# Last self attention: pieces of maxima and scores alternate over three pairs of banks, then the values

### Which function is being tuned?

```python
def _L3_attn_ref(x, ...):
    ...
    q = jnp.concatenate([q_c_norm, q_r], axis=-1)
    ...
    k = jnp.concatenate([k_c_norm, k_r], axis=-1)
    scores = jnp.einsum('bhqd,bhkd->bhqk', q, k) * scale
    causal = jnp.triu(jnp.full((t, t), -jnp.inf, dtype=scores.dtype), k=1)
    attn = jax.nn.softmax(scores + causal, axis=-1)
    ctx = jnp.einsum('bhqk,bhkd->bhqd', attn, v_c)
    out = jnp.einsum('bhtd,od->bhto', ctx, W_O)
    return out.transpose(0, 2, 1, 3).reshape(b, t, d)
```

### Which lines change?

In the first seven iterations the order on TensorE within a slot changes. Before: first scores of the next slot, both pieces of maxima, values, second scores. After: first piece, first scores, second piece, second scores, values. The turn of the bank pairs follows the new order. The last iteration has no pieces and keeps its order: both scores, then the values. VectorE, ScalarE and GpSimd keep their orders; no instruction is added or removed.

```diff
         for n, (it, s) in enumerate(every):
-            if n + 1 < len(every):
-                pair_of["s", n + 1, 0] = next(turning)
-            for p in maxima_in(it, s):
-                pair_of["m", *p] = next(turning)
-            if n + 1 < len(every):
-                pair_of["s", n + 1, 1] = next(turning)
+            for pr in range(2):
+                for p in maxima_in(it, s)[pr:pr + 1]:
+                    pair_of["m", *p] = next(turning)
+                if n + 1 < len(every):
+                    pair_of["s", n + 1, pr] = next(turning)
...
                     beside = maxima_in(it, s)
-                    if n + 1 < len(every):
-                        scores(n + 1, 0)
-                        if it == NI - 1:
-                            scores(n + 1, 1)
-                    for p in beside:
-                        maxima(*p)
+                    for pr in range(2):
+                        for p in beside[pr:pr + 1]:
+                            maxima(*p)
+                        if n + 1 < len(every):
+                            scores(n + 1, pr)
                     values(n)
-                    if n + 1 < len(every) and it < NI - 1:
-                        scores(n + 1, 1)
                     for o in others_in(it, s):
                         other(*o)
```

### Where does the old version spend its time?

The page is one execution under the profiler, slowest core; times in us unless marked ns, Lnnn a source line. Parts: engine busy times, 40 slices in busy tenths (PEclk is TensorE's granted clock), DMA queues, the critical chain, the costliest instruction groups (busy, mean ns, idle before and its releaser), DMA issues. The chain is left out here.

```text
span 3186.1 us, 49434 instructions
## 1 busy us (share of the span) xinstructions
PE 2869.2 (90%) x18742; PEld 1952.6 (61%) x18742; DVE 1948.6 (61%) x3120; ACT 1457.5 (46%) x2409; POOL 1213.5 (38%) x1003
## 2 busy tenths in 40 slices
PE   7879999999999989999998697799788789899877
PEld 6745555555555538878885465799666456444455
DVE  6656676766666754224226775555546768777676
ACT  4324444444444444333323264577432644455664
POOL 0136666666666650000004441466233422222232
PEclk9979999999999989999999897899899899799989
DMA  3000000000000002111100004677400000000010
GB/s 99 17 1 1 1 1 1 1 1 1 1 1 1 1 16 60 47 40 50 51 21 32 22 1 133 207 197 199 138 1 2 19 11 1 2 1 1 1 34 27
DMA packets 108692, 115.06 MB, mean 36 GB/s; under 512 B 13875, under 2 KB 93773, under 8 KB 108461
## 3 DMA queue, kind: packets, MB, share of 16 engines
q1 hardware_dynamic: 94733, 98.18, 9.8%
q0 software_dynamic: 7488, 9.48, 1.6%
q10 hardware_dynamic: 6240, 4.26, 0.4%
HBM read 101.34 MB, written 11.47 MB: 35 GB/s over the span
## 5 line engine op out<-in xcount | busy, mean ns | idle before, releaser
L839 POOL TENSOR_TENSOR ws<-ws 128x512 f32<-128x512 f32 (+1 forms) x448 | 570.7, 1297 | 206.7 <-ACT ws L965 206.6
L1023 DVE TENSOR_REDUCE mxa<-ps 128x1 f32<-128x512 f32 x512 | 329.5, 685 | 289.3 <-PE ps L885 289.1
L965 ACT ACTIVATE ws<-ps 128x512 f32<-128x512 f32 x512 | 277.8, 594 | 278.6 <-PE ps L860 254.0
L873 PE MATMUL ps<-ws,v 128*64 128x512 f32 (+1 forms) x1152 | 311.6, 619 | 0.0
L1222 POOL TENSOR_TENSOR x<-x,ys 128x256 f32<-128x256 f32 x16 | 11.8, 738 | 506.5 <-DVE ys L1433 506.5
L3791 ACT ACTIVATE pT<-ps 128x1024 f32<-128x1024 f32 (+1 forms) x192 | 150.0, 812 | 104.6 <-PE ps L3706 104.4
L3804 DVE TENSOR_REDUCE mx<-ps 128x2 f32<-128x1024 f32 (+1 forms) x192 | 175.4, 953 | 35.3 <-PE ps L3692 29.9
L1877 POOL TENSOR_TENSOR e<-e,sm 128x1232 f32<-128x1232 f32 x48 | 107.9, 2247 | 173.3 <-DVE sm L2147 173.3
L2607 DVE TENSOR_TENSOR w_lo<-w2a,w_hi 128x2048 fp32r<-128x2048 f32 x39 | 89.4, 2293 | 101.1 <-ACT w_hi L2494 101.1
L2406 PE MATMUL ps<-xT,w1r 128*128 128x128 f32 x1248 | 148.0, 278 | 0.0
L2406 PEld LDWEIGHTS ps<-xT,w1r 128*128 128x128 f32 x1248 | 144.8, 195 | 0.0
(11 more groups left out here) (545 smaller groups left out, 7371.1 us busy)
## 6 DMA issues: line engine op xcount, KB each, us to landing
w1r<-in_f_w SPq DMA_DIRECT2D x39, 1024.0 KB, 5.3
w_raw<-in_c_h SPq DMA_DIRECT2D x32, 512.0 KB, 3.7
w2a<-in_f_w SPq DMA_DIRECT2D x8, 1024.0 KB, 13.1
w_raw<-in_c_w SPq DMA_DIRECT2D x32, 128.0 KB, 2.3
x<-in_x SPq DMA_DIRECT2D x1, 2048.0 KB, 8.4
moe_rows<-rowbuf ACTq DMA_DIRECT2D x4, 512.0 KB, 8.4
moe_acc<-x ACTq DMA_DIRECT2D x1, 2048.0 KB, 8.0
x<-moe_acc SPq DMA_DIRECT2D x4, 512.0 KB, 5.5
```

The costliest lines, as they stand in the source:

```text
L839: pool.tensor_tensor(now[0:r, :], now[0:r, :], pf[0:r, n % RING, a, :], ALU.add).then_inc(added.sem, 1)
L873: ins = pe.matmul(g.bk(3)[SIDE[a], :], v[0:r, u // 2 % 2, t, u % 2 * P + a * HD:u % 2 * P + (a + 1) * HD], pf[0:r, n % RING, a, :], start= ...
L965: act.activation(pf[0:r, n % RING, a, :], g.bk(bk.bank[f"s{n}_{a}"])[0:r, :], ACT.Exp, bias=bias)\
L1023: dve.tensor_reduce(mxa[:, q % 2, half, a, j:j + 1], g.bk(4 + a), AXX, ALU.max).then_inc(bk.release(f"m{q}_{i}_{a}"), 1)
```

### How long did it take before?

| | |
|---|---|
| median of 3 runs | 3188.6 us (3185.04 to 3190.85) |
| the profiled execution: its own time | 3187.78 us |
| the profiled execution: span | 3186.1 us |
| mean granted TensorE clock | 0.945 |
| TensorE matmul busy (PE) | 2869.2 us, 90% |
| VectorE busy (DVE) | 1948.6 us, 61% |
| ScalarE busy (ACT) | 1457.5 us, 46% |
| L3804 reductions of the pieces, 192 on DVE | 175.4 us, mean 953 ns; 35.3 us idle before them |
| L3791 exponentials, 192 on ACT | 150.0 us, mean 812 ns; 104.6 us idle before them |

### What was predicted before the run?

The prediction took TensorE to bound the stretch. Waits of second scores and unhidden side work make about 37 us per iteration from 33, some 4 more; seven iterations make 28 us: 3216 us, between 3199 and 3231.

### Faster or slower?

New time over old: 1.0106, so slower.

The changed kernel takes 3221.98 us (median of 4 runs, 3219.88 to 3224.26), beside 3187.52 us for the kernel before on the same chip: the ratio is 1.0106, 95% interval [1.0093, 1.012], so it is slower by 34.5 us. The profiled execution took its 3218.2 us of span at a mean granted clock of 0.945, as before.

What follows compares the result with a forecast made beforehand.

Steps and rivals of the forecast that it cites:

- What bounds the stretch: In the changed iterations TensorE is the bound, busy 30.2 of 33 us; about 3 us idle is the most to win.
- The wait: Second scores wait for the reduction of their own slot's first piece, 1.66 us from that piece's start.
- The size of the loop: Full-width slot without side work: 1.66 us to second scores, scores 0.3, values 0.99, together 2.95, against 3.0 before.
- The stall: TensorE idle ahead of second scores: about 0.65 us in a full-width slot without a diagonal.
- The narrow slots: TensorE stalls some 0.5 us in a full-width slot with a diagonal and little in the narrow slots.
- The side work: In six of twelve slots side work no longer hides; a turn of the negated maxima adds 0.6 us.
- the addition: A turn's addition on VectorE ends 1.38 us after it starts; the reduction could start at 1.08: another 0.3 us.
- The sum: The slots added by width: about 37 us per iteration, some 4 us more; seven iterations make 28 us.
- The base of 33 us: Length of one iteration of twelve slots in the kernel before: 33 us.
- the likeliest case of 3216: Whole kernel: 3216 us predicted, with a chance of 0.86 for slower.

### Why was the prediction right, and which terms were off?

The main cause of the 34.5 us: the second scores moved to within one reduction of their own slot's first piece of maxima, whose bank pair they take over. The values, 0.99 us of TensorE's work that had stood ahead of the second scores, now stand behind them, so TensorE waits with nothing to fill the gap. The side work (turns and output projections) kept its place at the end of the slot, but it no longer runs inside a wait, so it lengthens the round. The runs show it from several sides. With the values put back ahead of the second scores the kernel took 3183.77 us, level with the kernel before. With reductions of 128 columns in place of up to 512 it took 3167.9 us, and TensorE's idle time per iteration fell from 7.7 to 1.7 us. With the side work moved into the wait it took 3192.58 us.

**What bounds the stretch.** The prediction said TensorE, with about 3 us idle per iteration to win at most. TensorE was busy 31.0 of 33.84 us, so 2.8 us were idle. With the short reductions the new order left 1.7 us idle per iteration, so a gain was there, but it needs faster readers. In the changed kernel a gap of 0.86 to 1.02 us stands in front of the second scores in each of three successive full-width slots. The Trainium skill, in "Perfetto Trace Analysis", section "Optimization Strategy", says that the same gap repeated on an engine that should be saturated can mean too little PSUM for the next tile. The trace agrees so far that the gap is a wait for a bank pair; but the number of pairs had not changed, and with the values back in between, the same three pairs left 3.9 us of such waits in place of 50.6.

**The wait.** The prediction named the second scores behind the reduction of the slot's own first piece. TensorE's waits of scores for reductions before matmuls came to 50.6 us, and those ahead of pieces fell from 21.3 to about 2 us (12.0 for reductions and 9.3 for exponentials before, 1.8 and 0.2 after).

**The size of the loop: a step that was mis-sized.** Forecast for a full-width slot without side work: 1.66 us from first piece to second scores, 0.3 for scores, 0.99 for the values, 2.95 together. Measured: 0.54 to the start of the reduction, 1.18, then 0.10 to the scores, 0.43 for the scores and 0.99 for the values, 3.24 together. The forecast took its 0.43 us to the reduction from a row in which an addition on VectorE ended just as the reduction started, so it was no clean measure of the piece. It also halved groups of four matmuls: 0.33 us for a pair of scores, where a pair takes 0.50 us behind the values or a wait and 0.39 or 0.40 right behind another pair. The stall was forecast as 0.65 us and measured as 0.86 to 1.03. The forecast took 1.0 us for the work in between, though its halves add up to 1.1; that it came near the measured 0.96 us was luck.

**The narrow slots: a wait that was put near nothing.** The forecast had some 0.5 us of stall in a full-width diagonal slot and little in the narrow ones. Of the 7.5 us that TensorE's matmuls waited for reductions in one iteration, 3.9 were in the four full-width slots without a diagonal, 1.1 in the two full-width diagonal ones (0.40 and 0.73) and 2.45 in the six narrow ones. Slots with pieces of 384 and 256 columns had 0.52 to 0.58 us each, as in front of these second scores:

```profile
2846.51 0.39 PE L3705 MATMUL ps<-qT,kT 64*128 64x256 f32 x2 [0.58 <-DVE mx L3800]
...
2877.45 0.39 PE L3705 MATMUL ps<-qT,kT 64*128 64x256 f32 x2 [0.55 <-DVE mx L3800]
```

**The side work.** The forecast added 0.6 us for a turn and 0.3 for the addition on VectorE. The turn added 0.59 (3.83 less 3.24). The addition put the reduction 0.71 in place of 0.54 us behind the piece, which is 0.17 and not 0.3: behind an addition the reduction started 1.30 us after the turn did and not 1.38, and without one it would be 1.13 and not 1.08. That side work no longer hides was the larger part. In the kernel before, a full-width round took 3.04 us from values to values, with a turn or without one; in the changed kernel it took 3.25 without side work and 4.00 with a turn and an addition. The six rounds of an iteration that hold side work grew by 4.26 us, the six others by 0.58. With the side work placed inside the wait, an iteration gives back 4.00 of 4.83 us.

**The sum.** Forecast some 4 us per iteration and 28 us in all; measured 4.83 us (33.84 to 38.67), seven times 33.8 us. The base of 33 us was read from a window that was not quite one iteration. The time of 3221.98 us lies in the range of 3199 to 3231, 6 us over the likeliest case of 3216. Part of that nearness is errors that offset each other: the loop and the narrow waits were put too low, the addition too high.

**The two halves.** The change has two halves: pieces and scores alternate, and the second scores stand ahead of the values. The alternation alone changed an iteration by -0.26 us, the early second scores alone by +1.85 (3202.31 us), and both by +4.83, so most of the loss comes from the two together. With early scores alone, the pair is emptied by ScalarE. Full-width slots then took 3.04 us, and 3.63 with a turn, as the addition on VectorE is not in that loop; with both it was 3.24, and 3.83 to 4.00. Into the first diagonal slot behind the full-width ones it was, from values to values, 2.72 us with early scores alone and 3.32 with both; there the exponential is that of the next, narrower block, while the reduction also waits for the mask. Of the 3.24 us by which both together cost more than the sum of the halves, 2.3 us lie in the six rounds with side work and 1.0 in the six others.

### What carries over to other kernels?

When buffers turn over in a ring, count the work between a fill and the fill that takes over its buffer, and hold it against the reader's latency from the fill's start (here 1.82 us: 0.54 to start, 1.18 to read, 0.10 to be seen). The longest independent piece of work, and any side work, belong inside that distance; behind it they lengthen the loop, here by the full 0.99 us of the values and 0.59 us of a turn. Narrow tiles belong in this count too, as the work in between shrinks with the reader's: pieces of 384 and 256 columns still left waits of 0.52 to 0.58 us. Before one makes a reader faster, one should look which wait takes its place: in the old order, reductions cut to 128 columns left an iteration at 33.85 us.

### What was not expected of the hardware?

In the old order, reductions cut from up to 1024 to 256 elements per partition left TensorE's waits within the iterations as long as they were: 9.7 us for VectorE and 9.3 for ScalarE became 20.9 for ScalarE alone. The 10.1 us between the two profiled spans lay wholly in the stretch before the first iteration, where pieces stand alone.

In one iteration of the changed kernel's profile the granted clock was 0.87 and 0.78 in the mean of two stretches of 5 us and 1.00 around them:

```profile
2925.00:2930.00 5.00, 4.25 (x52) 2.73 (x48) 3.29 (x6) 1.44 (x3) 1.20 (x3) 1.00 0.00 0
2930.00:2935.00 5.00, 3.96 (x30) 1.99 (x32) 3.13 (x5) 3.52 (x5) 0.73 (x1) 0.87 0.01 3
2935.00:2940.00 5.00, 4.33 (x27) 1.55 (x20) 2.36 (x2) 2.39 (x3) 0.00 (x0) 0.78 0.00 0
2940.00:2945.00 5.00, 3.98 (x29) 1.77 (x27) 3.64 (x5) 2.07 (x3) 0.00 (x0) 1.00 0.01 2
```

Within them the clock stood at the lower of its two levels, 1.2 GHz, from about 2933.8 to 2937.2 us, and at the upper, 2.4 GHz, before and after. TensorE had just been idle for 1.04 us in front of second scores, hardly longer than in other full-width slots (0.86 to 1.03 us), where the clock stayed up. That iteration took 40.03 us in place of 38.67, so the dip cost about 1.4 us of the 32.1 us between the profiled spans of the two kernels; its cause stays open.
